# Token block pipeline in a new order of steps, and token projections from f16 high and low parts

**Profile.** One profiled execution on the slowest core, in us unless ns is written; L12 is line 12 of the kernel. 1 busy time (PEld: TensorE's weight loads), 2 busy tenths in 40 slices (PEclk: granted clock), 3 DMA queues, 4 the chain that ended last, 5 costly groups with the idle time before them and its releaser, 6 DMA issues. The chain is left out here.

```text
span 5210.4 us, 96578 instructions
## 1 busy us (share of the span) xinstructions
PE 4343.3 (83%) x33952; PEld 2542.1 (49%) x33952; DVE 3113.3 (60%) x5236; ACT 2376.8 (46%) x3652; POOL 458.8 (9%) x396
## 2 busy tenths in 40 slices
PE   6554888989755699999999999999995877772995
PEld 3333666656444344444444444455552434332994
DVE  3212665644365677777777777777772566665333
ACT  1012444432232255555555555555553555553662
POOL 0001000000000000000000000000002344421331
PEclk9787999999877699999999999999997988886997
DMA  2333443435523301111020202020003222213436
GB/s 92 109 80 78 92 91 86 92 109 166 162 81 95 89 29 50 40 37 47 37 54 36 54 29 59 32 55 36 30 28 92 78 64 86 68 37 109 134 91 182
DMA packets 289739, 392.92 MB, mean 75 GB/s; under 512 B 84307, under 2 KB 264335, under 8 KB 280495
## 3 DMA queue, kind: packets, MB, share of 16 engines
q1 hardware_dynamic: 265570, 292.19, 21.5%
q10 hardware_dynamic: 12016, 67.13, 3.1%
q0 software_dynamic: 11776, 28.14, 1.6%
HBM read 193.43 MB, written 193.84 MB: 74 GB/s over the span
## 5 line engine op out<-in xcount | busy, mean ns | idle before, releaser
L1423 DVE TENSOR_REDUCE kpart<-kmps 128x1 f32<-128x448 f32 x2744 | 1580.7, 621 | 253.2 <-PE kmps L1331 246.6
L1393 ACT ACTIVATE kprob<-kscore 128x896 f32<-128x896 f32 x1400 | 1278.2, 917 | 946.8 <-PE kscore L1347 946.8
L1357 PE MATMUL kacc<-kprob,kvs 128*64 128x448 f32 x5600 | 1306.1, 543 | 10.0 <-ACT kprob L1393 10.0
L1331 PE MATMUL kmps<-kks,kqs 96*64 96x448 f16 x5488 | 927.8, 359 | 27.3 <-DMA kvs<-scratch_gv 25.6
L1347 PE MATMUL kscore<-kqs,kks 97*64 97x448 f16 x5600 | 775.7, 354 | 12.4 <-DMA kqs<-kmt 6.6
L1331 PEld LDWEIGHTS kmps<-kks,kqs 96*64 96x64 f16 x5488 | 323.6, 109 | 499.7 <-DVE kpart L1423 207.9
L1347 PEld LDWEIGHTS kscore<-kqs,kks 97*64 97x64 f16 x5600 | 328.9, 110 | 450.1 <-issue 319.6
L1357 PEld LDWEIGHTS kacc<-kprob,kvs 128*64 128x64 f32 x5600 | 385.2, 137 | 236.0 <-ACT kprob L1393 103.3
L561 PE MATMUL hscore<-hnaug,hcaug 128*112 128x280 f32 x896 | 253.5, 427 | 126.9 <-DMA hnaug<-in_onehot_dram 108.3
L494 ACT COPY hprobT<-htps 100x448 f32<-100x448 f32 x224 | 108.7, 535 | 320.9 <-PE htps L576 320.9
L561 PEld LDWEIGHTS hscore<-hnaug,hcaug 128*112 128x112 f32 x896 | 155.5, 184 | 192.7 <-DMA hnaug<-in_onehot_dram 108.5
(11 more groups left out here) (260 smaller groups left out, 5192.5 us busy)
## 6 DMA issues: line engine op xcount, KB each, us to landing
scratch_xrows<-kfill ACTq DMA_DIRECT2D x56, 1040.0 KB, 4.0
ext<-scratch_xrows SPq DMA_DIRECT2D x56, 260.0 KB, 3.1
hcaug<-scratch_caug SPq DMA_DIRECT2D x28, 462.0 KB
cy<-scratch_yrows SPq DMA_DIRECT2D x28, 448.0 KB, 12.9
hnaug<-scratch_nmap SPq DMA_DIRECT2D x28, 434.0 KB
hvwin<-scratch_vmap SPq DMA_DIRECT2D x112, 100.0 KB
kqs<-scratch_gq SPq DMA_DIRECT2D x48, 196.0 KB, 6.0
kks<-scratch_gk SPq DMA_DIRECT2D x24, 392.0 KB, 7.5
```

The source lines that it names most:

```text
L1331: last = nc.tensor.matmul(mps[h * QT:(h + 1) * QT, m % NMB, 0:CHUNK], qs[target][0:SPLIT, chunk, h, j * QT:(j + 1) * QT], ks[target][0:SPL ...
L1357: ins = nc.tensor.matmul(acc[at:at + 2 * HD, 0:CHUNK], vs[s][:, kt, h, :, :].rearrange("p a d -> p (a d)"), prob[:, kt % NPB, h, :], start ...
L1393: nc.scalar.activation(prob[:, kt % NPB, :, :], score[:, kt % 2, :, 0:CHUNK], ACT.Exp, scale=float(HD) ** -0.5).then_inc(expd, 1)
L1423: nc.vector.tensor_reduce(part[:, j, kc:kc + 1], mps[:, m % NMB, 0:CHUNK], AX.X, ALU.max).then_inc(reduced, 1)
```

**Starting point.**

| what | value |
|---|---|
| median of 3 runs | 5207.48 us (5202.05 to 5210.22) |
| the profiled execution, own time | 5212.05 us |
| its span | 5210.4 us |
| TensorE matmul busy | 4343.3 us, 83% |
| VectorE busy | 3113.3 us, 60% |
| ScalarE busy | 2376.8 us, 46% |
| GpSimd busy | 458.8 us, 9% |
| mean granted clock | 0.912 of full speed |
| token projections, from 1096 to 1410 us | TensorE busy 304.61 of 314 us, granted clock 0.98 |
| token block, from 4024 to 4720 us | TensorE busy 529.89 of 696 us, granted clock 0.85 |

**Computes.**

```python
def layer_norm(x, g, b):
    mu = jnp.mean(x, axis=-1, keepdims=True)
    var = jnp.mean(jnp.square(x - mu), axis=-1, keepdims=True)
    return (x - mu) * jax.lax.rsqrt(var + EPS) * g + b
...
# on x = _ln_t(t): query, key and value, 256 wide each, for global and for local attention
qkv = x @ in_w.T + in_b
...
x_comb = jnp.concatenate([x_global, x_local], axis=-1)
x_fused = jax.nn.silu(x_comb @ fus_w1.T + fus_b1) @ fus_w2.T + fus_b2
x = layer_norm(x + x_fused, gn_g, gn_b)
x_ffn = jax.nn.silu(x @ ffn_w1.T + ffn_b1) @ ffn_w2.T + ffn_b2
x = layer_norm(x + x_ffn, fn_g, fn_b)
...
# on _ln_t(t + the above): routing to 2 of 8 experts
logits = xf @ gate_w + gate_b
probs = jax.nn.softmax(logits, axis=-1)
top2_vals, top2_idx = jax.lax.top_k(probs, 2)
```

**Change tried.** In the token projections the weights are split once, and each chunk's normalised tokens once per chunk, into an f16 high part and an f16 low part. Each float32 product becomes three f16 products. For global queries and keys ScalarE now writes a float32 copy besides the f16 high part, and VectorE subtracts the two from SBUF. The group of products after which the next chunk's variance is taken is the fourth in place of the sixth.

In the token block the functions of the stages are called in an explicit order in place of a loop over lists; the computations of the stages stay. On TensorE the gate products and the second variance move from the end of a step to behind the first fusion product of the next one. On ScalarE the second square root moves with them. On VectorE the shifting of the logits moves from the end of a step to the start of the next, the probabilities move ahead of the low parts of the hidden layer, and the centring between those two parts. Waits for some writes of VectorE itself are dropped or moved to where they are needed. At the very end a maximum with one is taken of the number of tiles of each expert.

```diff
+        w16 = sb("iw16", [P, 2, 2, CT, 3 * C], F16)
+        x16 = sb("ix16", [P, 2, 2, CT, CHUNK], F16)
+        wide = sb("iwide", [P, 2, CHUNK])
...
+        SPLITS = ((0, 0), (0, 1), (1, 0))
...
-        half_g = 6
+        half_g = 4
...
                         if kind in "gl":
-                            wt = wg if kind == "g" else wl
+                            src = 0 if kind == "g" else 1
                             for k in range(CT):
-                                last = nc.tensor.matmul(bank[:, 0:CHUNK], wt[:, k, w * C + m * P:w * C + (m + 1) * P], xl[:, half, k, :],
-                                                        start=k == 0, stop=k == CT - 1)
+                                for n, (p, q) in enumerate(SPLITS):
+                                    last = nc.tensor.matmul(bank[:, 0:CHUNK], w16[:, src, p, k, w * C + m * P:w * C + (m + 1) * P], x16[:, half, q, k, :],
+                                                            start=k == 0 and n == 0, stop=k == CT - 1 and n == 2)
                         else:
-                            wt = wg if w == 0 else wl
                             for s in range(2):
                                 for k in range(CT):
-                                    last = nc.tensor.matmul(bank[0:TILE, s * C:(s + 1) * C], xl[:, half, k, (m + s) * TILE:(m + s + 1) * TILE],
-                                                            wt[:, k, 2 * C:3 * C], start=k == 0, stop=k == CT - 1)
+                                    for n, (p, q) in enumerate(SPLITS):
+                                        last = nc.tensor.matmul(bank[0:TILE, s * C:(s + 1) * C], x16[:, half, p, k, (m + s) * TILE:(m + s + 1) * TILE],
+                                                                w16[:, w, q, k, 2 * C:3 * C], start=k == 0 and n == 0, stop=k == CT - 1 and n == 2)
                         last.then_inc(grp, 1)
...
-                        ge(t, (normed, c + 1))
+                        ge(t, (x_lo, c + 1))
                         project(c, half, range(half_g))
                         if more:
                             variance(c + 1)
...
+                def high(c, half):
+                    ge(a, (normed, c + 1))
+                    ge(a, (grp, (c - 1) * NG if not isinstance(c, int) or c >= 1 else 0))
+                    nc.scalar.copy(x16[:, half, 0, :, :], xl[:, half, :, :]).then_inc(x_hi, 1)
...
+                            wait_low(c, j)
+                            nc.scalar.activation(wide[:, j % 2, :], src, ACT.Identity, bias=bg[:, 2 * w + m:2 * w + m + 1], scale=1.0 / WSCALE)
                             nc.scalar.activation(qk[:, half, w, 0, m, :], src, ACT.Identity,
-                                                 bias=bg[:, 2 * w + m:2 * w + m + 1]).then_inc(hi_done, 1)
+                                                 bias=bg[:, 2 * w + m:2 * w + m + 1], scale=1.0 / WSCALE).then_inc(hi_done, 1)
...
                 square(0)
                 root(0)
+                ge(a, (ld_w, 16 * 6))
+                for src, wt in enumerate((wg, wl)):
+                    nc.scalar.activation(w16[:, src, 0, :, :], wt[:, :, :], ACT.Identity, scale=WSCALE).then_inc(w_hi, 1)
+                high(0, 0)
...
                         evacuate(c, half, range(half_g))
                         if more:
                             root(c + 1)
-                        evacuate(c, half, range(half_g, NG))
+                        evacuate(c, half, range(half_g, 7))
+                        if more:
+                            high(c + 1, 1 - half)
...
+                def low(c, half):
+                    ge(v, (x_hi, c + 1))
+                    nc.vector.tensor_tensor(x16[:, half, 1, :, :], xl[:, half, :, :], x16[:, half, 0, :, :], ALU.subtract).then_inc(x_lo, 1)
...
-                            nc.vector.scalar_tensor_tensor(qk[:, half, w, 1, m, :], bank[:, 0:CHUNK], bg[:, 2 * w + m:2 * w + m + 1],
-                                                           qk[:, half, w, 0, m, :], ALU.add, ALU.subtract).then_inc(ev_d, 1)
+                            nc.vector.tensor_tensor(qk[:, half, w, 1, m, :], wide[:, j % 2, :], qk[:, half, w, 0, m, :], ALU.subtract).then_inc(ev_d, 1)
...
-                            nc.vector.tensor_tensor(vst[:, half, w, m:m + 2, :], bank[0:TILE, :].rearrange("p (s n) -> p s n", n=C),
-                                                    bias, ALU.add).then_inc(ev_d, 1)
+                            nc.vector.scalar_tensor_tensor(vst[:, half, w, m:m + 2, :], bank[0:TILE, :].rearrange("p (s n) -> p s n", n=C), 1.0 / WSCALE,
+                                                           bias, ALU.mult, ALU.add).then_inc(ev_d, 1)
...
+                for src, wt in enumerate((wg, wl)):
+                    ge(v, (w_hi, src + 1))
+                    nc.vector.scalar_tensor_tensor(w16[:, src, 1, :, :], wt[:, :, :], WSCALE, w16[:, src, 0, :, :], ALU.mult, ALU.subtract).then_inc(w_lo, 1)
+                low(0, 0)
...
                             normalise(c + 1, 1 - half, i + half)
+                            low(c + 1, 1 - half)
...
-        for s in range(NCHUNK + 3):
-            a, b, c, d = s, s - 1, s - 2, s - 3
-            for order, stages in ((PE, (("fus1", a, FT), ("mean3", c, 1), ("turn", d, 1), ("ffn1", b, FT), ("var3", c, 1), ("place", d, 1), ("fus2", a, CT), ("turnb", d, 1),
-                                        ("ffn2a", b, 1), ("var1", a, 1), ("ffn2b", b, 1), ("logits", c, 1), ("var2", b, 1))),
-                                  (ACTS, (("exp", d, 1), ("silu1", a, FT), ("sq3", c, 1), ("copy", d, 1), ("silu2", b, FT), ("sqrt3", c, 1), ("copyb", d, 1), ("sq1", a, 1), ("sqrt1", a, 1),
-                                          ("xshi", c, 1), ("ysq2a", b, 1), ("zhi", a, CT), ("ysq2b", b, 1), ("sqrt2", b, 1))),
-                                  (DVE, (("recip2", c, 1), ("scale2", c, 1), ("res2", c, CT), ("lo1", a, 2), ("prob", d, 1), ("centre3", c, 1), ("rank", d, 1),
-                                         ("lo2", b, 2), ("pick", d, 1), ("res1", a, CT), ("recip3", c, 1), ("xn", c, 1), ("recip1", a, 1), ("xslo", c, 1), ("scale1", a, 1),
-                                         ("z", a, CT), ("zlo", a, 1), ("logit", c, 1))),
-                                  (POOL, (("xlb", a, CT), ("x1s", a, CT), ("mulg", a + 1, 1), ("hig", a + 1, 1), ("hil", a + 1, 1), ("log", a + 1, 1), ("lol", a + 1, 1)))):
...
+        ORDER = {
+            "pe": (("fus1", 0, 0), ("logits", 3, 0), ("var2", 2, 0), ("fus1", 0, 1), ("fus1", 0, 2), ("fus1", 0, 3), ("mean3", 2, 0), ("turn", 3, 0),
+                   ("ffn1", 1, 0), ("ffn1", 1, 1), ("ffn1", 1, 2), ("ffn1", 1, 3), ("var3", 2, 0), ("place", 3, 0), ("fus2", 0, 0), ("fus2", 0, 1),
+                   ("turnb", 3, 0), ("ffn2", 1, 0), ("var1", 0, 0), ("ffn2", 1, 1)),
+            "act": (("sqrt2", 2, 0), ("exp", 3, 0), ("silu1", 0, 0), ("silu1", 0, 1), ("silu1", 0, 2), ("silu1", 0, 3), ("sq3", 2, 0), ("copy", 3, 0),
+                    ("silu2", 1, 0), ("silu2", 1, 1), ("silu2", 1, 2), ("silu2", 1, 3), ("sqrt3", 2, 0), ("copyb", 3, 0), ("sq1", 0, 0), ("sqrt1", 0, 0),
+                    ("xshi", 2, 0), ("ysq2", 1, 0), ("zhi", 0, 0), ("zhi", 0, 1), ("ysq2", 1, 1)),
+            "dve": (("logit", 3, 0), ("recip2", 2, 0), ("scale2", 2, 0), ("res2", 2, 0), ("res2", 2, 1), ("prob", 3, 0), ("lo1", 0, 0), ("centre3", 2, 0),
+                    ("lo1", 0, 1), ("rank", 3, 0), ("lo2", 1, 0), ("lo2", 1, 1), ("pick", 3, 0), ("res1", 0, 0), ("res1", 0, 1), ("recip3", 2, 0),
+                    ("xn", 2, 0), ("recip1", 0, 0), ("xslo", 2, 0), ("scale1", 0, 0), ("z", 0, 0), ("z", 0, 1), ("zlo", 0, 0)),
+            "pool": (("xlb", 0, 0), ("xlb", 0, 1), ("x1s", 0, 0), ("x1s", 0, 1), ("mulg", -1, 0), ("hi", -1, 0), ("hi", -1, 1), ("lo", -1, 0), ("lo", -1, 1)),
+        }
...
+                for a in range(NCHUNK + 3):
+                    b, c, d = a - 1, a - 2, a - 3
+                    fusion_up(a, 0)
+                    gate_logits(d)
+                    variance("var2", c, after("ysq2", c, 1))
+                    for m in range(1, FT):
+                        fusion_up(a, m)
+                    token_mean(c)
+                    turn_rows(d, 0)
+                    for m in range(FT):
+                        forward_up(b, m)
+                    variance("var3", c, after("sq3", c))
+                    positions(d)
+                    for m in range(CT):
+                        fusion_down(a, m)
+                    turn_rows(d, 1)
+                    forward_down(b, 0)
+                    variance("var1", a, after("sq1", a))
+                    forward_down(b, 1)
```

More of the change, by code:

```diff
@@ L889, in body @@
                             root(c + 1)
-                        evacuate(c, half, range(half_g, NG))
+                        evacuate(c, half, range(half_g, 7))
+                        if more:
+                            high(c + 1, 1 - half)
+                        evacuate(c, half, range(7, NG))
```

(165 more changed lines are left out.)

215 lines of the change are left out of this document (103 added, 112 removed).

**Outcome.** The edit saved 3.0% of the run time.

The changed kernel takes 5053.27 us (median of 4 runs, 5046.14 to 5057.92), against 5208.85 us of the kernel before on the same chip; the ratio is 0.9701, with a 95% interval of 0.9683 to 0.9718. The profiled execution has a span of 5049.4 us. The table shows where the time went by the two profiled executions (161.0 us between their spans); each stretch runs from the first or last start of its stage's own instructions.

A forecast was written before the change was run, and what follows sets the result against it. TensorE was taken to set the pace in the token projections; in the token block, its waits and end-of-step work were to shrink. 5207 - 59 (projections) - 3 (their start) - 82 (token block) = 5063 us, range 5015 to 5115.

The forecast's parts named there:

- 3 us at their start: Start of the token projections: the first square root no longer waits for the weights, saving 3 us more.
- Float32 products become three f16 products: Token projections: 1.14 us a group instead of 1.50, 1.40 a value group instead of 1.73; 59 us over 14 chunks.
- ScalarE and VectorE stay below TensorE: Token projections: some 6.5 and 10.3 us a chunk, gaining about 3.5 and 1, well below TensorE's 17.3.
- Taking the gate products and the second variance out of the end of the step: Token block: 8.3 us a step moves into idle time; net 6.3 us over some 13 steps, 82 us.
- 2 us for a later centring: Token block: square root, exponential and silu start later, and with them VectorE's centring, giving back about 2 us a step.
- probabilities ahead of the hidden low parts roughly cancel that their predecessors come later: Token block, VectorE's order: the earlier place of the probabilities and their later predecessors roughly cancel; no saving counted.
- Thirteen full steps: Token block: the net saving of 6.3 us a step was counted over some 13 full steps, giving 82 us.
- The clock: Token block: TensorE idles 7.92 us a step before the last ffn1 product, then runs at half rate; no separate saving.

**Why the prediction came out right, and which step of it failed.**

The kernel went from 5208.85 to 5053.27 us, a ratio of 0.9701 (0.9683 to 0.9718). The forecast was 5063 us, made of 59 us in the token projections, 3 us at their start and 82 us in the token block. The total held; in the token block two errors met, which is luck.

**The main cause.** In the token block (94.3 of the 155.6 us, by the two traces) the saving is that of the new order of the stages alone. With both orders put back and the f16 projections kept, the kernel took 5148.79 us and the block 737.7 us, as long as before (734.2). A step of the pipeline went from 48.8 to 40.5 us, mainly because TensorE stood less before its fourth ffn1 product (the last of the four products into the hidden layer of the feed-forward): in one step it waited there 7.92 us before and 2.45 after. That wait hung on VectorE, which centred the third norm only behind the last silu of the fusion and behind the probabilities. Two changes shortened it, and either alone brings most of the saving: VectorE's new order alone took 7.9 us off the step, the two pieces of TensorE moved out of its end alone 6.1, both 8.9. The projections brought the other 62 us: their matmuls span 321.4 us before and 259.5 after, with TensorE busy without a gap both times from the first product on.

**Float32 products become three f16 products: right.** The prediction took 1.14 us for a group of two products of 448 columns and 1.40 for a value group, 4.2 us a chunk and 59 us in all. Measured are 1.14 and 1.31 us; a chunk went from 21.9 to 17.3 us, 4.6 less, and the stage is 61.9 us shorter. Two float32 products took 1.50 us, so 0.75 each, against 0.19 for one f16 product, four times as much. The Trainium skill, "FP8 and Floating Point Precision", section "TensorE Precision Notes", says that a true float32 product goes through the array in four passes; by that rule, as an estimate, three f16 products are three quarters of the work, and the trace agrees with 4.54 against 6.0 us for four groups. The 3 us at the start came with the other sign: the first projection product began 20.4 us behind the first mean (1075.1 to 1095.5) where it had been 17.2 (1079.0 to 1096.2), since TensorE now waited 8.18 us there for VectorE's splitting of the weights. The first variance did come earlier, as forecast (5.7 us behind the first mean in place of 9.0), but this wait took the gain back. 14 x 4.6 - 3.2 = 61.2 us accounts for the stage.

**ScalarE and VectorE stay below TensorE: right.** In the new projections ScalarE was busy 125.25 and VectorE 151.39 of 240 us, TensorE 239.90.

**Taking the gate products and the second variance out of the end of the step: right a step, but only half of the account.** The prediction put 6.3 us a step on it: 8.3 out of the end of the step, into time in which TensorE was idle, less 2 us for a later centring. Done alone, with VectorE's order of before, it took 6.1 us off the step (49.4 to 43.4) and 60 us off the kernel (5148.79 to 5088.69), where 82 were forecast. Between a step of the one and a step of the other, 8.3 us left the end, the moved pieces took 5.0 us at their new place, and the wait ahead of the fourth ffn1 product shrank from 7.43 to 5.32 us: 5.4 us in all. So 2.9 of the 5.0 us did not fall into idle time, near the 2 that were given back. But the change does not depend on it: with the gate products and the variance put back at the end, and only VectorE's order new, the kernel took 5064.53 us, a ratio of 0.9704 against 0.9701 for the whole change, with a step of 41.5 against 40.5 us and a token block of 654.0 against 639.9.

**The failed step: "probabilities ahead of the hidden low parts roughly cancel that their predecessors come later".** VectorE's order was counted as nothing. Done alone it takes 7.9 us off the step (49.4 to 41.5), more than the other part; on top of the other part still 2.9 us (43.4 to 40.5), and 28 us by the ratios of the whole kernel (0.9755 to 0.9701 of 5208.85). The prediction knew that the centring is on the path, as it gave back 2 us for it, but it read the 7.92 us wait as room for moved work and had no term for the centring's own move ahead of a low part. The chain was there in the trace of before: this is VectorE, then ScalarE behind it, in a step of the kernel before (start us, us, engine, line, operation, names, idle before). TensorE's fourth ffn1 product starts at 4340.20, when the last line here has ended.

```profile
4328.15 1.43 DVE L1929 TENSOR_TENSOR mh<-mhf,mh 128x896 f16<-128x896 f32 x1 [3.39 <-ACT mhf L1867]
...
4331.09 2.18 DVE L1972 TENSOR_TENSOR mequal<-mequal,mbefore 112x256 f32<-112x256 f32 x1
4333.30 1.03 DVE L1973 TENSOR_TENSOR mabove<-mabove,mequal 112x256 f32<-112x256 f32 x1
...
4335.20 1.09 DVE L1953 TENSOR_TENSOR mxc<-mx,mps 128x896 f32<-128x896 f32 x1
```

```profile
4336.32 0.95 ACT L1873 ACTIVATE msq<-mxc 128x896 f32<-128x896 f32 x1 [8.20 <-DVE mxc L1953]
4337.18 0.99 ACT L1900 COPY mrows<-mtps 112x1024 f16<-112x1024 f16 x1
4338.07 1.02 ACT L1901 COPY mrows<-mtps 112x1024 f16<-112x1024 f16 x1
4338.98 0.65 ACT L1866 ACTIVATE mh<-mps,mb_n 128x448 f16<-128x448 f32 x1
4339.50 0.65 ACT L1867 ACTIVATE mhf<-mps,mb_n 128x448 f32<-128x448 f32 x1
```

And this is the same work on VectorE in the changed kernel:

```profile
4219.46 0.18 DVE L2097 TENSOR_REDUCE mtop<-mpair 112x4 f32<-112x32 f32 x1
...
4221.03 0.43 DVE L2104 TENSOR_TENSOR mequal<-mequal,mbefore 112x256 f32<-112x256 f32 x1
4221.49 0.42 DVE L2105 TENSOR_TENSOR mabove<-mabove,mequal 112x256 f32<-112x256 f32 x1
...
4222.50 1.08 DVE L2037 TENSOR_TENSOR mh<-mhf,mh 128x896 f16<-128x896 f32 x1
4223.50 1.08 DVE L2078 TENSOR_TENSOR mxc<-mx,mps 128x896 f32<-128x896 f32 x1
```

Before, VectorE stood 3.39 us for the last silu, then needed 5.7 us for the probabilities (4329.51 to 4335.20), and only then centred. After, the probabilities fill the time in which the silus are still running and take 3.0 us, and the centring does not wait for the last silu. Counted from the start of the step it ends no earlier than before (19.5 us into it, against 19.3), but the moved pieces, 5.9 us of TensorE, now stand ahead of it; with VectorE's old order and the pieces moved it ended 20.9 to 24.4 us into the step. So the new order pays for the delay that the moved pieces cause, and of the 2 us that the prediction gave back nothing is left to pay. The early place of the probabilities seems to count too: with the centring early but the probabilities late, the kernel took 5062.19 us, and the step 42.5 us, as TensorE waited up to 4.20 us for the ranks. By the whole kernel this is not clear of the spread (four runs from 5046.22 to 5075.61 us, the longest of them the profiled one).

**Thirteen full steps: too many.** Eleven steps became shorter by 5 us or more; the mean of the ten in the middle fell by 8.4 us (48.84 to 40.47), not by 6.3. 11 x 8.4 = 92 us is near the 94.3 measured, and 13 x 6.3 = 82 us came out near it by chance.

**The clock.** Of the shorter step a part is TensorE's clock. Where it had waited 7.92 us, its next six matmuls took 2.42 us, and where it waited 2.45 us, 1.31 us: the lower and the higher of its two levels, 1.2 and 2.4 GHz. Over 280 us in the middle of the block the granted clock rose from 0.85 to 0.95. In one of the twelve steps of the changed kernel they took 2.34 us, behind a wait of 2.08. The prediction named the half rate but gave it no term of its own. The Trainium skill, "TensorE: Matmul & The Clock Gate", section "HAM oscillation — how this bites in real kernels", describes a kernel whose waits for data throttle TensorE in every round, so that each round starts slow; the trace of before agrees, with the half rate behind its 7.92 us wait, and the one after, in the step with 1.31 us, keeps it at the second variance alone (3.00 us in place of 1.67).

**What to carry to other kernels.**

A long wait of the busiest engine can be filled with moved work or ended sooner: follow it back through every in-order engine until something could have run earlier. Two reorderings that shorten the same wait do not add up, and each can look idle when the other is there, so try each alone. A short operation that a long chain hangs on, as the centring here (1.1 us), belongs ahead of work that nobody waits for yet.

**What the runs showed of the hardware.**

VectorE's small instructions can take several times as long beside GpSimd's elementwise work: the product of two SBUF tiles of 112 x 256 took 0.43 us alone and 2.18 us beside a GpSimd product. Timeline of GpSimd in the step of the kernel before whose VectorE lines stand above:

```profile
4328.01 2.85 POOL L1756 TENSOR_SCALAR mx<-mx,mshift 128x448 f32<-128x448 f32 x2 [11.35 <-DMA mx<-scratch_x]
4330.83 2.16 POOL L1759 TENSOR_TENSOR mraw<-mraw,mrden 128x896 f32<-128x896 f32 x1
4333.05 2.08 POOL L1765 CAST matt<-mraw 128x896 f16<-128x896 f32 x2
```

VectorE's 2.18 us from 4331.09 end at 4333.27, just behind the GpSimd product that ends at 4332.99. The Trainium skill, "SBUF — State Buffer", section "SBUF: two separate sides", says that VectorE and GpSimd share a pair of SBUF ports as an exclusive lock, held for a whole instruction, and that a VectorE instruction with two SBUF inputs takes part in it against a GpSimd instruction that reads SBUF; this row agrees. The two comparisons ahead of it do not fit, as far as the rough spans of GpSimd tell: they too have both inputs in SBUF and took 0.43 and 0.42 us, the first wholly and the second by half beside GpSimd's additions. An instruction with a single input can be stretched as well: with VectorE's old order and the moved pieces of TensorE, one that took 0.18 us elsewhere took 2.08 (4283.65 to 4285.73), beside a GpSimd product from 4283.62 to 4285.68. A new order of VectorE also moves such collisions: after the change they fall on the choice of rows (3.18 us for a pair that took 0.42), behind which TensorE waited 1.56 us in that step.
